# Input transfers cut at shifted columns, casts reordered, and TensorE's opening passes fed from a built-in constant

## The chip, the cores and the metric

One core of a Trainium2 chip runs the whole kernel. The metric is the device time of one launch in microseconds, and less is better. The times before are the median of 3 runs; the profile is one further execution, recorded by the hardware profiler.

## What is computed

The kernel is one block of a small vision transformer: patch embedding, a layer norm with attention of 16 heads, and a layer norm with a feed-forward layer whose weights are rounded to -1, 0 and 1. Only the first step, the embedding, is touched by the change. In the reference it is:

```python
# x: (16, 3, 96, 96); W: (256, 768); b: (256,); cls_token: (1, 1, 256); pos_embed: (1, 37, 256)
patches = x.reshape(B, C, nph, PATCH, npw, PATCH).transpose(0, 2, 4, 1, 3, 5).reshape(B, 36, 768)
proj = jnp.einsum('bnd,ed->bne', patches, W) + b
out = jnp.concatenate([cls, proj], axis=1) + pos_embed
...
h = _L0_tok_ref(x, ...)
h = h + _L0_attn_ref(_layernorm(h, axis=-1), ...)
h = h + _L0_ffn_ref(_layernorm(h, axis=-1), ...)
```

There are 16 images of 37 tokens, 592 tokens in all, each of width 256.

## The kernel before

**Tiles.** The 592 tokens are five token tiles (`TILES`): four of 128 and one of 80. The contraction over 768 patch elements is six blocks of 128 (`KP = 6`), called k = 0 to 5. For each k one matrix of 128 partitions by 848 columns holds the embedding weights (columns 0 to 255, `DIM`) and the tokens' patch elements (columns 256 to 847). Six transfers of 424 KB each (L260), issued one behind the other by SyncE, bring them into `xw_sb`. Behind them on the same queue stand `first_sb` (bias, class token and positions), `wv`, and the other weights.

**Precision in two parts.** A float32 product is made from float32r parts: `hi` is the value cast, `lo` is the value less `hi`. ScalarE makes `hi` (L453, `inputs_hi`), except for the weights of k = 0, which VectorE casts (L615); VectorE makes `lo` (L611, `inputs_lo`). Each of the two counts its finished pieces in a semaphore, `xwh_done` for `hi` and `xw_ready` for `lo`. TensorE adds three products for each token tile and k (L876, `embed`, parts 0, 1 and 2): token hi by weight hi, token hi by weight lo, token lo by weight hi. That makes 5 x 6 x 3 = 90 matmuls, here called passes, each of 256 columns. A 91st to 95th pass (L956), one for each token tile, adds `first` (bias, class token and positions) by a one-hot matrix, and closes the tile with `emb_done`.

**Order on TensorE.** It first multiplies a tile of ones that VectorE fills (L601) with itself: 7 matmuls of 128 columns (`WARM`, L921), which the trace shows as 14 instructions. Then it takes k = 0 for all five token tiles part by part, then k = 1 and 2 in the same way, then k = 3 for token tiles 0 to 2. The rest follows tile by tile (`embed_rest`, L946): token tile 0 with k = 4 and 5 and its pass of L956, tile 1 the same, tile 2 the same, tiles 3 and 4 from k = 3 on. In the middle of tile 4 stands `transposes(0)` (L888) of the first normalised token tile, and behind it `values` (L913), whose first matmul begins where the embedding ends.

**Order on VectorE.** Ones; then two copies that make the one-hot matrix (L605), which wait for a pattern of GpSimd; then the weights of k = 0 (L615); then the `lo` pieces in the order of k, those of k = 0 to 3 in two pieces each (256 weight columns and 592 token columns), k = 4 whole, k = 5 cut at column 384 (`PIECE`) with `first` (L626) between its two pieces. Then come the statistics of token tile 0 (L641, L644, L647), and those of tile 1 mixed with the refinement of the inverse root for tile 0 (L657, L660) and its normalisation (L665). The inverse root itself is GpSimd's (L321).

The order written out for TensorE ahead of `values`:

```python
            for i in range(NT - 1):
                finish(embed_rest(i))
            rest = embed_rest(NT - 1)
            some(rest, 1)
            pe.wait_ge(consts_ready, 1)
            transposes(0)
            finish(rest)
```

Of the kernel before, what the change touches and what calls it, by code (L numbers as in the profile page):

```python
# [22 lines left out]
F32 = mybir.dt.float32  # L23
# [38 lines left out]
PIECE = DIM + 128  # L62

EARLY = 4
# [14 lines left out]
def vit_block(nc, xw, wqk, wv, wo, w1, w2, bias_cols, bias_rows, first_rows, out):  # L79
    with ExitStack() as ctx:  # L80
# [42 lines left out]
        xw_sb, xw_hi, xw_lo = (a[:, :].rearrange("p (k n) -> p k n", k=KP) for a in (xw_sb, xw_hi, xw_lo))  # L123
# [73 lines left out]
        ld_xw = [sem(f"ld_xw{k}") for k in range(KP)]  # L197
# [60 lines left out]
        def _(sp):  # L258
            for k in range(KP):
                sp.dma_start(xw_sb[:, k, :], xw[k]).then_inc(ld_xw[k], 16)  # L260
# [164 lines left out]
        def _(act):  # L425
# [25 lines left out]
            def inputs_hi(k, a, b):  # L451
                act.wait_ge(ld_xw[k], 16)
                act.activation(xw_hi[:, k, a:b], xw_sb[:, k, a:b], ACT.Copy).then_inc(xwh_done, 1)  # L453

            inputs_hi(0, DIM, PIECE)
            inputs_hi(0, PIECE, XWC)
            for k in range(1, KP - 1):
                inputs_hi(k, 0, XWC)
            inputs_hi(KP - 1, 0, PIECE)
            inputs_hi(KP - 1, PIECE, XWC)  # L460
# [139 lines left out]
        def _(dve):  # L600
            dve.memset(ones[:, :], 1.0).then_inc(ones_ready, 1)  # L601

            dve.wait_ge(rows_of_ready, 4)
# [4 lines left out]
            def inputs_lo(k, his, a, b):  # L608
                if his:
                    dve.wait_ge(xwh_done, his)  # L610
                dve.tensor_tensor(xw_lo[:, k, a:b], xw_sb[:, k, a:b], xw_hi[:, k, a:b].bitcast(F32),  # L611
                                  ALU.subtract).then_inc(xw_ready, 1)

            dve.wait_ge(ld_xw[0], 16)
            dve.tensor_copy(xw_hi[:, 0, 0:DIM], xw_sb[:, 0, 0:DIM]).then_inc(weights0_done, 1)  # L615
            dve.wait_ge(weights0_done, 1)
            inputs_lo(0, 0, 0, DIM)
            inputs_lo(0, 2, DIM, XWC)
            for k in range(1, EARLY):
                inputs_lo(k, k + 2, 0, DIM)  # L620
                inputs_lo(k, k + 2, DIM, XWC)
            for k in range(EARLY, KP - 1):
                inputs_lo(k, k + 2, 0, XWC)
            inputs_lo(KP - 1, KP + 1, 0, PIECE)
# [3 lines left out]
            inputs_lo(KP - 1, KP + 2, PIECE, XWC)  # L628
# [71 lines left out]
            together(variance0(0))  # L700
            together(variance0(1), refine0(0))
# [162 lines left out]
        def _(pe):  # L864
# [54 lines left out]
            pe.wait_ge(ones_ready, 1)  # L919
            for _ in range(WARM):  # L920
                mm(B[7][:, 0:128], ones[:, :], ones[:, :], start=True, stop=True)  # L921
            pe.wait_ge(weights0_done, 1)
            pe.wait_ge(xwh_done, 1)
            embed(0, 0, (0,))
            pe.wait_ge(xwh_done, 2)
            for i in range(1, NT):
                embed(i, 0, (0,))
            pe.wait_ge(xw_ready, 1)
            for i in range(NT):
                embed(i, 0, (1,))  # L930
            pe.wait_ge(xw_ready, 2)
            for i in range(NT):
                embed(i, 0, (2,))
            for k in range(1, EARLY):
                tiles = range(NT if k < EARLY - 1 else LATE)
                pe.wait_ge(xwh_done, k + 2)
                for i in tiles:
                    embed(i, k, (0,))
                pe.wait_ge(xw_ready, 2 * k + 1)
                for i in tiles:  # L940
                    embed(i, k, (1,))
                pe.wait_ge(xw_ready, 2 * k + 2)
                for i in tiles:
                    embed(i, k, (2,))

            def embed_rest(i):  # L946
                t, n = TILES[i]
                for k in range(EARLY if i < LATE else EARLY - 1, KP):
                    if i == 0 or (i == 1 and k == KP - 1):
                        pe.wait_ge(xw_ready, EARLY + k + 1 + i)  # L950
# [269 lines left out]
```

## Time and profile before

| | us |
|---|---|
| median of 3 runs | 118.87 |
| lowest and highest run | 118.61, 119.21 |
| the profiled execution's own time | 119.06 |
| its span from first to last instruction | 117.3 |

The profiled execution's own time is 1.76 us above its span, and 0.19 us above the median. TensorE is busy for 113.3 us of the span (97%), VectorE for 84.7, ScalarE for 66.3 and GpSimd for 63.5. In the profile PE is TensorE's matmuls, PEld its weight loads, DVE VectorE, ACT ScalarE, POOL GpSimd and SPq the queue that issues transfers. Times of a row count from the start of the span.

### The profile page before, as it was taken

The page shows a single profiled execution, that of the slowest core. Times are in us where ns is not written, and L with a number is a line of the kernel's source. Part 1 is how long each engine was busy: PE and PEld are TensorE (multiplying, and loading weights), DVE is VectorE, ACT ScalarE, POOL GpSimd, SP SyncE. Part 2 cuts the span into 40 slices and gives each one's busy share as a digit, 9 for nine tenths or more (in the row PEclk, how much of TensorE's full clock was granted, in tenths as well). Part 3 has the DMA queues.
Part 4 walks back from the last instruction along what each step waited for, and adds up shares of the span by engine and source line. Part 5 has one row for each costly group of instructions (what it writes and reads, how often), then busy time and mean ns, then how long its engine had stood idle before and what let it go on. Part 6 is the DMA issues. An engine that isn't in the chain of part 4 may idle for free.

```text
span 117.3 us, 4230 instructions
## 1 busy us (share of the span) xinstructions
PE 113.3 (97%) x1735; PEld 105.9 (90%) x1735; DVE 84.7 (72%) x219; ACT 66.3 (57%) x147; POOL 63.5 (54%) x92
## 2 busy tenths in 40 slices
PE   6999999999999999999999999999999999999991
PEld 6989998779878999999999999999999999999990
DVE  0849879659969757879797979787967889134282
ACT  4538844877236545767676766456230139976640
POOL 6100193799144465669876989937002146999000
PEclk9999999999999999999999999999999999999999
DMA  3999999997745530000000000000000000000014
GB/s 106 308 371 403 414 417 443 404 341 161 160 120 127 130 92 0 6 6 0 6 6 0 6 0 6 6 0 8 0 6 0 0 6 0 0 0 0 8 45 162
DMA packets 3947, 12.52 MB, mean 107 GB/s; under 512 B 914, under 2 KB 1545, under 8 KB 3416
## 3 DMA queue, kind: packets, MB, share of 16 engines
q1 hardware_dynamic: 3634, 11.70, 28.8%
q10 hardware_dynamic: 294, 0.55, 2.1%
q8 instruction: 14, 0.23, 0.8%
q14 instruction: 5, 0.04, 0.1%
HBM read 9.21 MB, written 0.61 MB: 84 GB/s over the span
## 4 chain that ended last, share of the span: by engine, by line
PE 87%; DMA 5%; DVE 3%; ACT 1%; SPq 1%; issue 0%; DVEq 0%
PE bank L1009 24%; PE bank L1085 12%; PE bank L913 12%; PE bank L1135 8%; PE bank L1150 8%; PE bank L1064 7%; PE bank L1047 5%; DMA xw_sb<-in_xw 5%; PE bank L1033 5%; PE bank L876 4%; DVE xw_lo L611 3%; PE bank L888 2%; ACT xw_hi L453 1%; DVE late L856 1%; SPq L260 1%; PE bank L956 1%
## 5 line engine op out<-in xcount | busy, mean ns | idle before, releaser
L1009 PE MATMUL bank<-xn_hi,wqk_hi 128*128 128x288 f32 (+1 forms) x64 | 20.5, 321 | 0.0
L321 POOL TENSOR_TENSOR rs<-ve,power 128x1 f32<-128x1 f32 (+1 forms) x10 | 6.0, 605 | 26.4 <-DVE ve L647 26.4
L1009 PE MATMUL bank<-xn_lo,wqk_hi 128*128 128x288 f32 (+1 forms) x64 | 19.1, 299 | 0.0
L1009 PE MATMUL bank<-xn_hi,wqk_lo 128*128 128x288 f32 (+1 forms) x64 | 19.0, 297 | 0.0
L367 POOL TENSOR_TENSOR probs<-probs,rinv 128x296 f32<-128x296 f32 x16 | 12.6, 790 | 7.3 <-DVE rinv L789 7.0
L362 POOL TENSOR_TENSOR SM<-SM,top 128x296 f32<-128x296 f32 x16 | 10.6, 683 | 5.4 <-DVE top L778 5.4
L1009 PEld LDWEIGHTS bank<-xn_hi,wqk_hi 128*128 128x128 f32 x64 | 12.0, 188 | 0.8 <-DVE xn_lo L685 0.2
L338 POOL TENSOR_TENSOR wqk_lo<-wqk_sb,wqk_hi 128x512 fp32r<-128x512 f32 x8 | 10.3, 1287 | 4.3 <-ACT wqk_hi L523 4.1
L504 ACT ACTIVATE z_hi<-bank,cols 128x296 fp32r<-128x296 f32 x16 | 7.2, 504 | 8.6 <-PE bank L1064 8.6
L1009 PEld LDWEIGHTS bank<-xn_lo,wqk_hi 128*128 128x128 f32 x64 | 12.0, 188 | 0.0
L1009 PEld LDWEIGHTS bank<-xn_hi,wqk_lo 128*128 128x128 f32 x64 | 12.0, 188 | 0.0
L913 PE MATMUL bank<-wv_split,xn_hi 128*128 128x512 f32 (+1 forms) x40 | 12.0, 401 | 0.0
L741 DVE TENSOR_SCALAR qk<-bank,cols 128x296 f32<-128x296 f32 x16 | 8.0, 502 | 5.5 <-PE bank L1009 5.3
L1085 PE MATMUL bank<-wo_hi,z_hi 128*128 128x256 f32 (+1 forms) x40 | 11.7, 293 | 0.0
L1085 PE MATMUL bank<-wo_lo,z_hi 128*128 128x256 f32 (+1 forms) x40 | 11.2, 281 | 0.0
L1085 PE MATMUL bank<-wo_hi,z_lo 128*128 128x256 f32 (+1 forms) x40 | 11.2, 280 | 0.0
L497 ACT ACTIVATE qk<-bank,cols 128x288 f32<-128x288 f32 x16 | 8.0, 502 | 5.5 <-PE bank L1009 4.3
L414 ACT ACTIVATE late<-bank,cols 128x256 f32<-128x256 f32 (+1 forms) x16 | 8.2, 511 | 4.6 <-PE bank L1135 4.0
L1150 PE MATMUL bank<-w2q,h_hi 128*128 128x256 f32 (+1 forms) x40 | 10.0, 283 | 0.0
L1150 PE MATMUL bank<-w2q,h_lo 128*128 128x256 f32 (+1 forms) x40 | 9.9, 280 | 0.0
L596 DVE TENSOR_TENSOR h_lo<-late,h_hi 128x336 fp32r<-128x336 f32 x8 | 4.5, 568 | 7.3 <-ACT h_hi L422 7.3
L1064 PEld LDWEIGHTS bank<-PT,Vc 37*64 37x64 f32 x512 | 8.2, 134 | 1.3 <-issue 1.0
(94 smaller groups left out, 321.3 us busy)
## 6 DMA issues: line engine op xcount, KB each, us to landing
xw_sb<-in_xw SPq DMA_DIRECT2D x6, 424.0 KB, 6.1
w_sb<-in_w SPq DMA_DIRECT2D x2, 1024.0 KB, 12.1
wqk_sb<-in_wqk SPq DMA_DIRECT2D x1, 1536.0 KB, 16.4
Vc<-Vt SPq DMA_DIRECT2D x11, 128.0 KB
wv_sb<-in_wv SPq DMA_DIRECT2D x2, 512.0 KB, 8.2
wo_sb<-in_wo SPq DMA_DIRECT2D x1, 1024.0 KB, 20.0
wqk_sb<-in_wqk SPq DMA_DIRECT2D x1, 512.0 KB, 8.9
out<-late SPq DMA_DIRECT2D x4, 128.0 KB, 1.7
```

What stands on the lines that cost most here:

```text
L338: pool.tensor_tensor(wqk_lo[par][:, :], src, wqk_hi[par][:, :].bitcast(F32), ALU.subtract).then_inc(wq_ready, 1)
L362: pool.tensor_tensor(d, d, each(top[:, h, :]), ALU.subtract).then_inc(sub_ready, 1)
L367: pool.tensor_tensor(d, d, each(rinv[:, h, :]), ALU.mult).then_inc(p_ready, 1)
L414: act.activation(hr[n % RELUS][:, 0:t1 - t0], U_BANK[n % 3][:, 0:t1 - t0], ACT.Relu, bias=cols[:, 24 + f:25 + f]).then_inc(relu_done, 1)
L497: act.activation(patches(QT[:, c * HALF:(c + 1) * HALF]), J_BANK[c][:, 0:BLOCKS * (SEQ - 1)].rearrange("p (m s) -> p m s", m=BLOCKS), ACT. ...
L741: dve.tensor_scalar(KT[:, c * HALF:(c + 1) * HALF], J_BANK[c][:, 0:HALF], cols_of(1, j), None, ALU.add).then_inc(k_ready, 1)
L913: last = mm(V_BANK[at][0:n, :], a[:, k, t:t + n], b[:, k, c], start=(m == 0 and k == 0), stop=(m == 2 and k == KD - 1))
L1009: last = mm(dst, a[:, w], src, start=(m == 0), stop=(m == len(terms) - 1))
L1064: last = mm(Z_BANK[part][64 * h:64 * h + 64, c], Vc[at, b, d:d + 64], PT[at, h, c], start=True, stop=True)
L1085: last = mm(O_BANK[i][0:n, 0:DIM], a[:, tok], b[:, w], start=(j == 0 and m == 0), stop=(j == PAIRS - 1 and m == 2))
L1135: last = mm(U_BANK[n % 3][:, 0:t1 - t0], w1q[:, k * FF + f * 128:k * FF + f * 128 + 128], b[:, k, t0:t1], start=(m == 0), stop=(m == len(t ...
L1150: last = mm(D_BANK[i][0:n, 0:DIM], a[:, f, t:t + n], w2q[:, f * DIM:(f + 1) * DIM], start=(f == 0 and m == 0), stop=(f == FT - 1 and m == 1))
```

## The change

The six matrices are written in the chip's memory one behind the other as 5088 columns, and these are cut into seven transfers (`PARTS`) with borders 512 columns into each matrix (`CUT = DIM + 256`). Part 0 is 512 columns (256 KB): the weights and token tiles 0 and 1 of k = 0. Parts 1 to 5 are 848 columns (424 KB) each: token tiles 2 to 4 of k - 1, then the weights and tiles 0 and 1 of k. Part 6 is the last 336 columns (168 KB): tiles 2 to 4 of k = 5. The casts follow: part 0 in two pieces on each engine, part 1 in two, parts 2 to 5 whole on ScalarE, part 2 in two on VectorE, parts 3 to 6 whole.

On TensorE, k = 0 to 3 now go first through token tiles 0 and 1 (parts 0, 1, 2), then through the others. The opening passes multiply the constant 1.0 that the program's own start has in place, read as 128 by 128, so they wait for no instruction of VectorE. On VectorE the copies of the one-hot matrix move from the front to behind the first four `lo` pieces, and the `lo` piece of part 6 moves behind the statistics of token tile 0; token tile 2 waits for it ahead of k = 5. `ones` is still filled, for a later matmul.

```diff
--- before.py
+++ after.py
@@ -59,7 +59,10 @@
 
 FIRST = SEQ + 2
 
-PIECE = DIM + 128
+CUT = DIM + 256
+
+PARTS = [(0, CUT)] + [(k * (TOKENS + DIM) + CUT, (k + 1) * (TOKENS + DIM) + CUT) for k in range(KP - 1)] + [
+    ((KP - 1) * (TOKENS + DIM) + CUT, KP * (TOKENS + DIM))]
 
 EARLY = 4
 
...
@@ -256,8 +260,8 @@
 
         @block.sync
         def _(sp):
-            for k in range(KP):
-                sp.dma_start(xw_sb[:, k, :], xw[k]).then_inc(ld_xw[k], 16)
+            for n, (a, b) in enumerate(PARTS):
+                sp.dma_start(xw_in[:, a:b], xw[128 * a:128 * b].rearrange("(p c) -> p c", p=128)).then_inc(ld_xw[n], 16)
             sp.dma_start(first_sb[:, :], first_rows).then_inc(ld_small, 16)
             for k in range(KD):
                 sp.dma_start(wv_sb[:, k, :], wv[:, k, :]).then_inc(ld_wv[k], 16)
@@ -448,16 +452,15 @@
                 act.wait_ge(v_done, at + 1)
                 act.activation(Vt[0:n, i, half * 512:half * 512 + 512], V_BANK[at][0:n, :], ACT.Copy).then_inc(v_ready, 1)
 
-            def inputs_hi(k, a, b):
-                act.wait_ge(ld_xw[k], 16)
-                act.activation(xw_hi[:, k, a:b], xw_sb[:, k, a:b], ACT.Copy).then_inc(xwh_done, 1)
-
-            inputs_hi(0, DIM, PIECE)
-            inputs_hi(0, PIECE, XWC)
-            for k in range(1, KP - 1):
-                inputs_hi(k, 0, XWC)
-            inputs_hi(KP - 1, 0, PIECE)
-            inputs_hi(KP - 1, PIECE, XWC)
+            def inputs_hi(n, a, b):
+                act.wait_ge(ld_xw[n], 16)
+                act.activation(xw_his[:, a:b], xw_in[:, a:b], ACT.Copy).then_inc(xwh_done, 1)
+
+            inputs_hi(0, DIM, CUT)
+            inputs_hi(1, CUT, XWC)
+            inputs_hi(1, XWC, XWC + CUT)
+            for n in range(2, KP + 1):
+                inputs_hi(n, *PARTS[n])
             act.wait_ge(ld_small, 16)
             act.wait_ge(filled, 5)
             act.activation(first[0:FIRST, :], first_sb[:, :], ACT.Copy).then_inc(fh_done, 1)
@@ -600,32 +603,31 @@
         def _(dve):
             dve.memset(ones[:, :], 1.0).then_inc(ones_ready, 1)
 
+            def inputs_lo(his, a, b):
+                if his:
+                    dve.wait_ge(xwh_done, his)
+                dve.tensor_tensor(xw_los[:, a:b], xw_in[:, a:b], xw_his[:, a:b].bitcast(F32),
+                                  ALU.subtract).then_inc(xw_ready, 1)
+
+            dve.wait_ge(ld_xw[0], 16)
+            dve.tensor_copy(xw_his[:, 0:DIM], xw_in[:, 0:DIM]).then_inc(weights0_done, 1)
+            dve.wait_ge(weights0_done, 1)
+            inputs_lo(0, 0, DIM)
+            inputs_lo(1, DIM, CUT)
+            inputs_lo(2, CUT, XWC)
+            inputs_lo(3, XWC, XWC + CUT)
             dve.wait_ge(rows_of_ready, 4)
             for part in range(2):
                 dve.tensor_copy(onehot[64 * part:64 * part + 64, :].rearrange("p (m s) -> p m s", m=IMAGES),
                                 rows_of[:, :].unsqueeze(1).broadcast_to([64, IMAGES, SEQ])).then_inc(onehot_ready, 1)
 
-            def inputs_lo(k, his, a, b):
-                if his:
-                    dve.wait_ge(xwh_done, his)
-                dve.tensor_tensor(xw_lo[:, k, a:b], xw_sb[:, k, a:b], xw_hi[:, k, a:b].bitcast(F32),
-                                  ALU.subtract).then_inc(xw_ready, 1)
-
-            dve.wait_ge(ld_xw[0], 16)
-            dve.tensor_copy(xw_hi[:, 0, 0:DIM], xw_sb[:, 0, 0:DIM]).then_inc(weights0_done, 1)
-            dve.wait_ge(weights0_done, 1)
-            inputs_lo(0, 0, 0, DIM)
-            inputs_lo(0, 2, DIM, XWC)
-            for k in range(1, EARLY):
-                inputs_lo(k, k + 2, 0, DIM)
-                inputs_lo(k, k + 2, DIM, XWC)
-            for k in range(EARLY, KP - 1):
-                inputs_lo(k, k + 2, 0, XWC)
-            inputs_lo(KP - 1, KP + 1, 0, PIECE)
+            inputs_lo(4, XWC + CUT, 2 * XWC)
+            inputs_lo(4, 2 * XWC, 2 * XWC + CUT)
+            for n in range(3, KP):
+                inputs_lo(n + 2, *PARTS[n])
             dve.wait_ge(fh_done, 1)
             dve.tensor_tensor(first[64:64 + FIRST, :], first_sb[:, :], first[0:FIRST, :].bitcast(F32),
                               ALU.subtract).then_inc(first_ready, 1)
-            inputs_lo(KP - 1, KP + 2, PIECE, XWC)
 
             def values_weights_lo(half):
                 c = slice(half * 512, half * 512 + 512)
@@ -698,6 +700,7 @@
                                   apply_absolute_value=True).then_inc(abs_done, 1)
 
             together(variance0(0))
+            inputs_lo(KP + 2, *PARTS[KP])
             together(variance0(1), refine0(0))
             together(refine0(1))
             transposed_lo(0)
@@ -916,38 +919,36 @@
                             last.then_inc(v_done, 1)
                         yield
 
-            pe.wait_ge(ones_ready, 1)
+            warm = nc.const_aps.tensor(1.0, [128, 128], F32)
             for _ in range(WARM):
-                mm(B[7][:, 0:128], ones[:, :], ones[:, :], start=True, stop=True)
+                mm(B[7][:, 0:128], warm, warm, start=True, stop=True)
             pe.wait_ge(weights0_done, 1)
-            pe.wait_ge(xwh_done, 1)
-            embed(0, 0, (0,))
-            pe.wait_ge(xwh_done, 2)
-            for i in range(1, NT):
-                embed(i, 0, (0,))
-            pe.wait_ge(xw_ready, 1)
-            for i in range(NT):
-                embed(i, 0, (1,))
-            pe.wait_ge(xw_ready, 2)
-            for i in range(NT):
-                embed(i, 0, (2,))
-            for k in range(1, EARLY):
-                tiles = range(NT if k < EARLY - 1 else LATE)
-                pe.wait_ge(xwh_done, k + 2)
+            for k in range(EARLY):
+                pe.wait_ge(xwh_done, k + 2 if k else 1)
+                for i in range(2):
+                    embed(i, k, (0,))
+                pe.wait_ge(xw_ready, (1, 4, 6, 7)[k])
+                for i in range(2):
+                    embed(i, k, (1,))
+                if k == 0:
+                    pe.wait_ge(xw_ready, 2)
+                for i in range(2):
+                    embed(i, k, (2,))
+                tiles = range(2, NT if k < EARLY - 1 else LATE)
+                pe.wait_ge(xwh_done, k + 3 if k else 2)
                 for i in tiles:
-                    embed(i, k, (0,))
-                pe.wait_ge(xw_ready, 2 * k + 1)
-                for i in tiles:
-                    embed(i, k, (1,))
-                pe.wait_ge(xw_ready, 2 * k + 2)
+                    embed(i, k, (0, 1))
+                pe.wait_ge(xw_ready, (3, 5, 7, 8)[k])
                 for i in tiles:
                     embed(i, k, (2,))
 
             def embed_rest(i):
                 t, n = TILES[i]
                 for k in range(EARLY if i < LATE else EARLY - 1, KP):
-                    if i == 0 or (i == 1 and k == KP - 1):
-                        pe.wait_ge(xw_ready, EARLY + k + 1 + i)
+                    if i == 0:
+                        pe.wait_ge(xw_ready, k + 4)
+                    if i == 2 and k == KP - 1:
+                        pe.wait_ge(xw_ready, k + 5)
                     embed(i, k, (0, 1, 2))
                     yield
                 if i == 0:
@@ -1095,6 +1096,7 @@
                         next(passes)
                 scores(j)
                 if j == 0:
+                    pe.wait_ge(ones_ready, 1)
                     pe.wait_ge(abs_done, 2)
                     pe.wait_ge(v_ready, 7)
                     mm(TOTAL, ones[:, :], absum[:, :], start=True, stop=True).then_inc(total_done, 1)
@@ -1195,10 +1197,11 @@
     tok[:, 1:] = p
     xt = tok.reshape(TOKENS, PATCH_DIM).T.reshape(KP, 128, TOKENS)
     wt = g["L0_tok_W"].T.reshape(KP, 128, DIM)
+    flat = np.concatenate([wt, xt], 2).transpose(1, 0, 2).reshape(128, KP * (TOKENS + DIM))
     wq, wk, wvt = (g[f"L0_attn_W_{n}"].reshape(HEADS * HEAD_DIM, DIM).T for n in "QKV")
     wqk = np.stack([a.reshape(KD, 128, PAIRS, 128) for a in (wq, wk)], 3)
     arrays = {
-        "xw": np.ascontiguousarray(np.concatenate([wt, xt], 2)),
+        "xw": np.concatenate([flat[:, a:b].ravel() for a, b in PARTS]),
         "wqk": np.ascontiguousarray(wqk.transpose(1, 2, 0, 3, 4)).reshape(128, PAIRS * KD * 256),
         "wv": two(wvt, FF),
         "wo": two(g["L0_attn_W_O"].transpose(0, 2, 1).reshape(HEADS * HEAD_DIM, DIM), DIM).reshape(128, PAIRS * DIM),
```

## Rows read from the trace of the kernel before

**Rows 1.** Windows: busy us (and instructions) of each engine, clock, DMA share, GB/s.

```profile
core 0: us, PE busy (x) PEld busy (x) DVE busy (x) ACT busy (x) POOL busy (x), PEclk, DMA share, GB/s
0.80:4.28 3.48, 3.16 (x14) 3.06 (x15) 1.47 (x5) 1.74 (x3) 2.15 (x12) 1.00 0.71 243
4.28:8.33 4.05, 4.05 (x31) 3.70 (x30) 2.26 (x4) 2.03 (x3) 0.00 (x0) 1.00 0.92 312
8.33:8.51 0.18, 0.01 (x1) 0.00 (x0) 0.02 (x1) 0.13 (x1) 0.00 (x0) 1.00 0.99 396
8.51:12.66 4.15, 4.06 (x30) 3.76 (x30) 4.07 (x8) 3.64 (x6) 0.00 (x0) 1.00 1.02 410
...
14.26:17.30 3.04, 3.04 (x28) 3.04 (x27) 2.12 (x10) 1.39 (x4) 3.04 (x4) 1.00 1.01 408
17.30:26.71 9.41, 9.41 (x47) 7.33 (x46) 6.89 (x26) 6.76 (x16) 6.68 (x9) 1.00 1.02 388
26.71:117.30 90.59, 87.97 (x1580) 83.50 (x1579) 66.39 (x166) 49.58 (x117) 51.31 (x65) 1.00 0.14 34
```

**Rows 2.** The chain that ended last, up to 17 us: start, us, what.

```profile
1.71 5.82 DMA xw_sb<-in_xw
7.55 0.92 ACT xw_hi L453
8.49 3.19 DVE xw_lo L611 x5
11.73 1.09 PE bank L876 x6
12.82 0.23 PE bank L956
...
16.43 0.22 PE bank L888 x2
```

**Rows 3.** TensorE in order of time: start, us, ..., count, idle before it.

```profile
1.12 3.35 PE L921 MATMUL bank<-ones 128*128 128x128 f32 x14 [1.12 <-DVE ones L601]
4.28 1.12 PE L876 MATMUL bank<-xw_hi 128*128 128x256 f32 x5
5.24 0.75 PE L876 MATMUL bank<-xw_lo,xw_hi 128*128 128x256 f32 x5
5.83 0.75 PE L876 MATMUL bank<-xw_hi,xw_lo 128*128 128x256 f32 x5
6.42 0.74 PE L876 MATMUL bank<-xw_hi 128*128 128x256 f32 x5
8.51 0.87 PE L876 MATMUL bank<-xw_hi 128*128 128x256 f32 x5 [0.18 <-ACT xw_hi L453]
12.66 0.39 PE L956 MATMUL bank<-first,onehot 128*128 128x256 f32 x1
14.26 0.28 PE L876 MATMUL bank<-xw_hi 128*128 128x256 f32 x1
16.26 0.38 PE L888 MATMUL bank<-ident,xn 128*128 128x128 f32 x2
17.30 0.62 PE L913 MATMUL bank<-wv_split,xn_hi 128*128 128x512 f32 x2
21.65 0.20 PEld L888 LDWEIGHTS bank<-ident,xn 128*128 128x128 f32 x2 [0.25 <-ACT xn L438]
```

**Rows 4.** ScalarE in order of time, same columns.

```profile
3.83 0.79 ACT L453 ACTIVATE xw_hi<-xw_sb 128x128 fp32r<-128x128 f32 x2 [1.75 <-DMA xw_sb<-in_xw]
4.92 0.91 ACT L453 ACTIVATE xw_hi<-xw_sb 128x848 fp32r<-128x848 f32 x1 [0.30 <-DMA xw_sb<-in_xw]
7.55 0.91 ACT L453 ACTIVATE xw_hi<-xw_sb 128x848 fp32r<-128x848 f32 x1 [1.71 <-DMA xw_sb<-in_xw]
8.64 1.96 ACT L453 ACTIVATE xw_hi<-xw_sb 128x848 fp32r<-128x848 f32 x2 [0.18 <-DMA xw_sb<-in_xw]
10.85 1.01 ACT L453 ACTIVATE xw_hi<-xw_sb 128x384 fp32r<-128x384 f32 x2 [0.25 <-DMA xw_sb<-in_xw]
```

**Rows 5.** VectorE in order of time, same columns.

```profile
2.88 1.02 DVE L605 CAST onehot<-rows_of 64x592 fp32r<-64x592 f32 x2 [1.82 <-POOL rows_of L299]
3.93 0.29 DVE L615 CAST xw_hi<-xw_sb 128x256 fp32r<-128x256 f32 x1
12.19 0.42 DVE L626 TENSOR_TENSOR first<-first_sb,first 39x256 fp32r<-39x256 f32 x1
12.64 0.64 DVE L611 TENSOR_TENSOR xw_lo<-xw_sb,xw_hi 128x464 fp32r<-128x464 f32 x1
13.20 0.42 DVE L641 BATCH_NORM_STATS2 stat<-bank 128x6 f32<-128x256 f32 x1
13.87 0.16 DVE L647 TENSOR_SCALAR ve<-mv 128x1 f32<-128x1 f32 x1
15.27 0.54 DVE L665 TENSOR_SCALAR xn<-bank,mv,rt 128x256 f32<-128x256 f32 x1
```

**Rows 6.** Groups of one shape, 0 to 17.3 us: busy, mean ns.

```profile
L453 ACT ACTIVATE xw_hi<-xw_sb 128x128 fp32r<-128x128 f32 x1 | 0.3, 309 | 1.7 <-DMA xw_sb<-in_xw 1.7
L453 ACT ACTIVATE xw_hi<-xw_sb 128x384 fp32r<-128x384 f32 x1 | 0.5, 526 | 0.2 <-DMA xw_sb<-in_xw 0.2
L453 ACT ACTIVATE xw_hi<-xw_sb 128x848 fp32r<-128x848 f32 x4 | 3.7, 913 | 2.3 <-DMA xw_sb<-in_xw 2.2
L611 DVE TENSOR_TENSOR xw_lo<-xw_sb,xw_hi 128x256 fp32r<-128x256 f32 x4 | 1.7, 425 | 2.0 <-ACT xw_hi L453 2.0
L611 DVE TENSOR_TENSOR xw_lo<-xw_sb,xw_hi 128x384 fp32r<-128x384 f32 x1 | 0.6, 551 | 0.0
L611 DVE TENSOR_TENSOR xw_lo<-xw_sb,xw_hi 128x848 fp32r<-128x848 f32 x1 | 1.0, 1041 | 0.0
L876 PEld LDWEIGHTS bank<-xw_lo,xw_hi 128*128 128x128 f32 x24 | 3.8, 189 | 0.0
L921 PEld LDWEIGHTS bank<-ones 128*128 128x128 f32 x14 | 3.1, 330 | 1.1 <-DVE ones L601 1.1
```

More of the change, by code:

```diff
@@ L122, in vit_block @@
             [("h_lo", [128, FT * TOKENS], F32R)])
-        xw_sb, xw_hi, xw_lo = (a[:, :].rearrange("p (k n) -> p k n", k=KP) for a in (xw_sb, xw_hi, xw_lo))
+        xw_in, xw_his, xw_los = xw_sb[:, :], xw_hi[:, :], xw_lo[:, :]
+        xw_hi, xw_lo = (a[:, :].rearrange("p (k n) -> p k n", k=KP) for a in (xw_hi, xw_lo))
         Vc = Vc[:, :].rearrange("p (b n) -> p b n", n=FF)
@@ L194, in vit_block @@
         D_BANK = [B[0], B[1], B[2], B[3], B[5]]
-        ld_xw = [sem(f"ld_xw{k}") for k in range(KP)]
+        ld_xw = [sem(f"ld_xw{n}") for n in range(len(PARTS))]
         ld_small, ld_cols, ld_rows = sem("ld_small"), sem("ld_cols"), sem("ld_rows")
```

## Prediction, made before the changed kernel was run

> **What bounds the kernel now.** I read the windows first. From 26.71 us on the weight loads and matmuls leave TensorE almost no gap: 87.97 us busy of 90.59 [rows 1]. Nothing of the change lies there, so that stretch can only be shifted. The change lives ahead of 17.30 us, where `values` begins [rows 3], and the question is by how much it moves that point. The matmul column hides small waits, as ends are modelled; the weight loads show them better: 3.76 us of the 4.15 from 8.51, but all 3.04 us of the 3.04 from 14.26 [rows 1].
>
> The chain that ended last says what TensorE waits for [rows 2]: not for its own work but for a transfer that takes until 7.53, then ScalarE's cast, then five `lo` pieces of VectorE, and only from 11.73 for itself. ScalarE's rows give the landings: it waited for each transfer, and started at 3.83, 4.92, 7.55, 8.64, within a cast of 9.6, and 10.85 for the six [rows 4]. All are about 1.05 to 1.1 us apart except the third, which is 2.6 us behind the second. The rate agrees: 312 GB/s from 4.28 to 8.33, 396 to 410 behind it [rows 1]. So in this head the input is what comes late, and TensorE has little slack in either direction.
>
> One pass of 256 columns costs 0.117 us when passes follow each other: groups of five begin at 5.24, 5.83 and 6.42 [rows 3]. The opening passes run slower although they have half the columns: 14 of them fill 1.12 to 4.28, 0.225 us each, with weight loads of 330 ns against 189 ns later [rows 3, 6]. Two transposes of the same 128 float32 columns take 0.22 us together at 16.43 [rows 2], half as much each. So TensorE is at 1.2 GHz there and at 2.4 GHz from about 4.6, although the clock column reads 1.00 in every window, also in the first [rows 1].
>
> **The change part by part, against 17.30 us.**
>
> *Opening passes.* They waited 1.12 us, for VectorE's ones [rows 3]. With the constant they can start with the other engines, at about 0.85. Their 14 x 0.225 = 3.15 us then end at 4.01, 0.27 us earlier than 4.28.
>
> *Part 0.* It is 168 KB smaller. At the 410 GB/s of [rows 1] this is 172,032 B / 410 = 0.42 us, so it lands at 3.41. The weights' cast by VectorE takes 0.29 us [rows 5], ScalarE's 256 columns lie between 309 ns (128 columns) and 526 ns (384), I take 0.41 [rows 6]. Both are done by 3.83, under the opening passes, and TensorE starts embedding at 4.02 instead of 4.28: a gain of 0.26 at this point. By the Trainium skill, "TensorE: Matmul & The Clock Gate", Part 1, the gate opens on a window that doesn't reset with the kernel and so varies from run to run; by it the clock could rise as late as before and the first three passes from 4.02 would run slow, 0.1 us each. That would cost nothing here, because of the wait two paragraphs below.
>
> *Parts 1 to 5.* Each ends 0.42 us earlier in the byte stream than the transfer of the same number before. I keep the gap behind the second, since it may be of the memory side as well as of the order. Landings: 4.50, 7.12, 8.22, 9.2, 10.42. The seventh issue on SyncE costs nothing, since part 6 is issued by about 4 us and the data is the limit.
>
> *TensorE, k = 0 and 1.* Six passes on tiles 0 and 1 until about 4.95 (the second `lo` piece of 256 columns ends at 4.25 + 0.43). Tiles 2 to 4 wait for part 1's first cast: 336 columns, about 0.49 us from 4.51, so 5.02. Nine passes end at 6.1, six of k = 1 at 6.82 (its `lo` of 512 columns, 0.69 us, is ready at 6.31). That is 21 passes, and then part 2 is wanted, which lands at 7.12 and is cast in 0.91 us [rows 6]: TensorE stands still from 6.82 to 8.05, 1.2 us, where before it stood 0.18 [rows 3]. Before, 30 passes were done by then and 31 followed up to 12.66; now 40 follow, or 4.68 us, and the pass of L956 could come at 12.73. The gain of the early start is gone: with finer borders TensorE eats the same bytes sooner and waits at the same gap.
>
> *The one-hot copies.* Their 1.02 us [rows 5] move to 6.3 to 7.3 on VectorE, inside this wait for part 2; they cost nothing. Without that cover they would delay the next `lo` by 1 us.
>
> *The end of the data chain.* Part 5 lands at 10.42, 0.42 earlier, but is cast whole: 0.91 and 1.04 us, where the first piece of the last transfer took 0.53 and 0.55 [rows 6]. So 10.42 + 0.91 = 11.34, + 0.02 + 1.04 = 12.40; VectorE's next instruction starts 0.07 before the end of one before it, as in its rows, and `first` takes 0.42 [rows 5], so 12.75. The pass of L956 of tile 0 starts at 12.80, which was 12.66: +0.14. TensorE's own count above, 12.73, says nearly the same.
>
> *The last piece behind the statistics.* Before, it ran at 12.64, ahead of the statistics, and tile 1 wanted it [rows 5]. Now tile 2 wants it. TensorE from 12.80 has this pass, 7 of tile 1 and 3 of tile 2: 11 x 0.117, so it wants it at 14.09. VectorE: the pass's 0.39 us [rows 3], so statistics from 13.20 (it was 13.20 then too, since the 0.64 us piece stood in front); L647 begins 0.67 later [rows 5] at 13.87, and the piece 0.13 behind it at 14.00. 336 columns lie between 425 ns (256) and 551 ns (384) [rows 6], I take 0.50: done 14.50, TensorE goes on at 14.55. Before, that same pass began at 14.26 [rows 3]. So +0.29 us here, of which 0.46 is TensorE waiting for VectorE. Behind it stand the same 26 passes, all without a gap [rows 1]: `values` begins at 17.30 + 0.29 = 17.59. The refinement for tile 0 waits for GpSimd anyhow, and `xn`, done at 15.81 [rows 5], was wanted at 16.26 [rows 3]; a delay of 0.05 to 0.1 lies under that.
>
> *Behind 17.30.* At 21.68 TensorE waits for a normalised tile that hangs on VectorE's chain, and that chain is shifted by 0.1 to 0.2 only, so some of the 0.29 may come back. I take +0.25 in all. Sum: 119.06 + 0.25 = 119.31 for an execution like the profiled one, which stands 0.19 above the median; for a median **119.1 us**. A difference under 0.5%, 0.6 us, can't be told from no change in this kernel.
>
> **Rivals.**
>
> *The gap goes* (faster). It is one gap, between the second and third landing, while all six transfers were queued; it may belong to that mix of transfers, or not come every time. For it: the stream runs at 410 GB/s behind it [rows 1], and landings without it would be 2.6 - 1.1 = 1.5 us earlier [rows 4]. Against it: nothing in the change alters the rate of the bytes. Then TensorE is bound by itself from 4.02: 61 passes are 7.1 us, plus 0.3 of early waits, 11.45; `first` is ready before that (12.75 - 1.5 = 11.25). The pass of L956 comes 1.3 earlier than in my sum, the wait for the last piece stays, and `values` begins at 16.3: 1.0 earlier than before, so 117.9, and in between if only part of the gap goes.
>
> *The landings don't move up* (slower). Seven transfers, the first in rows of 2 KB, may bring no earlier landing of part 5: 10.85 instead of 10.42. It decides from 0.35 us of lateness on, since nothing between part 5 and the pass of L956 has slack. +0.25 + 0.42: 119.55; with the slowest row group later still, 119.9.
>
> *The clock falls in the new wait* (slower). 1.2 us of rest come at 6.8, some 2.2 us after the clock rose. In this trace no rest of such length is seen in the head, so nothing there excludes it. Passes would cost 0.117 more until it rises again; the opening passes show at least 3.16 us at the low level [rows 1], which is 1.6 us lost: 120.7. The Trainium skill, same page and part, lets the clock fall only after a whole idle window; by it this rival would not occur.
>
> *The change does nothing.* The waits move but the end doesn't: 118.9. It is inside my forecast's own range.
>
> **How the numbers follow.** Forecast 0.62 (118.7 to 119.4), gap gone 0.15, landings not earlier 0.15, clock 0.05, other 0.03. Of the forecast's 0.62 nearly all is within 0.5% of 118.87 (118.28 to 119.46). Of the second about two thirds is faster by more, of the third two thirds slower, and of the rest all slower: faster 0.14, same 0.67, slower 0.19. The likeliest is 119.1. The range reaches from a gap mostly gone (118.1) to late landings (119.8); outside it are the whole gap gone, the clock and the slowest landings.
>
> **What would show it.** Right: L921 starts near 0.85 and L876 near 4.02; ScalarE's first cast at 3.4; TensorE idle over 1 us before about 8; the pass of L956 at 12.7 to 12.9; a wait of about 0.45 us on L611 before 14.6; L913 at 17.5 to 17.7. Wrong: part 2 landing before 6.5, or part 5 not near 10.4; no wait on the last piece; weight loads of 330 ns behind 8 us.

## Result and the profile after

| | before | changed |
|---|---|---|
| median of 22 runs each, us | 119.06 | 119.44 |
| lowest, highest | 118.39, 119.72 | 118.67, 120.37 |
| profiled execution, own time | 119.06 | 118.92 |

The ratio is 1.004, with a 95% interval of 1.0021 to 1.0059: 0.4% slower, about 0.5 us. A second set, `a0_after_again` below, gave 1.0036 (1.001 to 1.0062). The first profile of the changed kernel has 118.92, 0.5 us below the median. ScalarE in order of time (start, us, ..., what it waited for), which answers to [rows 4]:

```profile
3.41 0.42 ACT L457 ACTIVATE xw_hi<-xw_sb 128x256 fp32r<-128x256 f32 x1 [1.32 <-DMA xw_sb<-in_xw]
4.67 1.00 ACT L457 ACTIVATE xw_hi<-xw_sb 128x336 fp32r<-128x336 f32 x2 [0.84 <-DMA xw_sb<-in_xw]
6.24 0.91 ACT L457 ACTIVATE xw_hi<-xw_sb 128x848 fp32r<-128x848 f32 x1 [0.57 <-DMA xw_sb<-in_xw]
7.62 1.96 ACT L457 ACTIVATE xw_hi<-xw_sb 128x848 fp32r<-128x848 f32 x2 [0.47 <-DMA xw_sb<-in_xw]
9.73 1.29 ACT L457 ACTIVATE xw_hi<-xw_sb 128x848 fp32r<-128x848 f32 x2 [0.16 <-DMA xw_sb<-in_xw]
```

Here most of the gap behind the second landing is absent, 1.57 us instead of 2.63, though the next landing is late too (1.38 behind it). In all, part 5 lands at 9.73, 1.12 earlier than the sixth transfer before and 0.69 earlier than forecast. Even so the values begin at 17.12, only 0.18 earlier. TensorE in the same profile:

```profile
3.97 0.72 PE L879 MATMUL bank<-xw_hi 128*128 128x256 f32 x2
12.23 0.38 PE L957 MATMUL bank<-first,onehot 128*128 128x256 f32 x1
13.96 0.19 PEld L879 LDWEIGHTS bank<-xw_hi 128*128 128x128 f32 x1 [0.37 <-DVE xw_lo L609]
17.12 0.62 PE L916 MATMUL bank<-wv_split,xn_hi 128*128 128x512 f32 x2
```

The one-hot pass is 0.43 earlier than in [rows 3], the first pass of tile 2's last block 0.30, the values 0.18. The wait of 0.37 us ahead of 13.96 is for the `lo` piece that was moved behind the statistics.

The second profile, of the same kernel (own time 119.48, near the median of the 22 runs), has the gap. Its lines follow: the chain that ended last, ScalarE, TensorE's weight loads, VectorE, and TensorE's matmuls.

```profile
1.71 5.38 DMA xw_sb<-in_xw
7.12 0.92 ACT xw_hi L457
8.07 4.91 PE bank L879 x39
```

```profile
3.48 0.42 ACT L457 ACTIVATE xw_hi<-xw_sb 128x256 fp32r<-128x256 f32 x1 [1.39 <-DMA xw_sb<-in_xw]
4.60 1.01 ACT L457 ACTIVATE xw_hi<-xw_sb 128x336 fp32r<-128x336 f32 x2 [0.70 <-DMA xw_sb<-in_xw]
7.12 1.96 ACT L457 ACTIVATE xw_hi<-xw_sb 128x848 fp32r<-128x848 f32 x2 [1.51 <-DMA xw_sb<-in_xw]
...
10.31 1.29 ACT L457 ACTIVATE xw_hi<-xw_sb 128x848 fp32r<-128x848 f32 x2 [0.17 <-DMA xw_sb<-in_xw]
```

```profile
8.07 0.19 PEld L879 LDWEIGHTS bank<-xw_hi 128*128 128x128 f32 x1 [1.12 <-ACT xw_hi L457]
12.59 0.19 PEld L879 LDWEIGHTS bank<-xw_hi,xw_lo 128*128 128x128 f32 x1
12.81 0.19 PEld L957 LDWEIGHTS bank<-first,onehot 128*128 128x128 f32 x1
14.54 0.19 PEld L879 LDWEIGHTS bank<-xw_hi 128*128 128x128 f32 x1 [0.37 <-DVE xw_lo L609]
```

```profile
12.34 0.42 DVE L629 TENSOR_TENSOR first<-first_sb,first 39x256 fp32r<-39x256 f32 x1
13.92 0.15 DVE L649 TENSOR_SCALAR ve<-mv 128x1 f32<-128x1 f32 x1
13.99 0.50 DVE L609 TENSOR_TENSOR xw_lo<-xw_sb,xw_hi 128x336 fp32r<-128x336 f32 x1
```

```profile
12.82 0.38 PE L957 MATMUL bank<-first,onehot 128*128 128x256 f32 x1
14.54 0.39 PE L879 MATMUL bank<-xw_hi 128*128 128x256 f32 x1 [0.17 <-DVE xw_lo L609]
14.77 0.28 PE L879 MATMUL bank<-xw_lo,xw_hi 128*128 128x256 f32 x1
17.69 0.63 PE L916 MATMUL bank<-wv_split,xn_hi 128*128 128x512 f32 x2
26.92 0.36 PE L1010 MATMUL bank<-xn_hi,wqk_hi 128*128 128x288 f32 x1
```

The chain runs from the third transfer through one cast into 39 passes of TensorE itself, where [rows 2] had five pieces of VectorE. The weight loads show that VectorE was hardly earlier: `first` was done at 12.76, and the one-hot pass (the one of L957) loaded its weights at 12.81, 0.22 us behind the load before it, where the usual distance is 0.12. Against [rows 3] the one-hot pass is 0.16 later and the values 0.39.

### The profile page after: what moved, and what is told of

It reads as the page before. It is cut to its first block, busy times and chain, and to the rows that moved or that the text cites. A ratio compares the mean times of both kernels' runs of the same rounds, so it can differ in the third digit from the quotient of the medians.

```text
span 117.2 us, 4230 instructions
## 1 busy us (share of the span) xinstructions
PE 113.4 (97%) x1735; PEld 106.1 (91%) x1735; DVE 84.5 (72%) x218; ACT 66.5 (57%) x147; POOL 63.5 (54%) x92
## 4 chain that ended last, share of the span: by engine, by line
PE 86%; DMA 6%; DVE 3%; SPq 2%; ACT 1%; issue 1%; DVEq 0%
PE bank L1010 24%; PE bank L1086 12%; PE bank L916 12%; PE bank L1137 8%; PE bank L1152 8%; PE bank L1065 7%; DMA xw_sb<-in_xw 6%; PE bank L1048 5%; PE bank L1034 5%; PE bank L879 3%; PE bank L891 2%; SPq L264 2%; DVE xw_lo L609 1%; ACT xw_hi L457 1%; DVE late L859 1%
## 5 line engine op out<-in xcount | busy, mean ns | idle before, releaser
L1010 PE MATMUL bank<-xn_hi,wqk_hi 128*128 128x288 f32 (+1 forms) x64 | 20.5, 321 | 0.0
L1010 PE MATMUL bank<-xn_lo,wqk_hi 128*128 128x288 f32 (+1 forms) x64 | 19.1, 299 | 0.0
L1010 PE MATMUL bank<-xn_hi,wqk_lo 128*128 128x288 f32 (+1 forms) x64 | 19.0, 298 | 0.0
L1010 PEld LDWEIGHTS bank<-xn_hi,wqk_hi 128*128 128x128 f32 x64 | 12.0, 188 | 0.8 <-DVE xn_lo L687 0.2
L1010 PEld LDWEIGHTS bank<-xn_lo,wqk_hi 128*128 128x128 f32 x64 | 12.0, 188 | 0.0
L1010 PEld LDWEIGHTS bank<-xn_hi,wqk_lo 128*128 128x128 f32 x64 | 12.0, 188 | 0.0
L407 ACT ACTIVATE xn_hi<-bank 128x256 fp32r<-128x256 f32 (+1 forms) x10 | 3.7, 368 | 10.1 <-PE bank L891 10.1
```

The costliest lines, as they stand in the source:

```text
L1010: last = mm(dst, a[:, w], src, start=(m == 0), stop=(m == len(terms) - 1))
```

## Experiments

All ratios are to the kernel before, measured with it on the same chip; the interval behind a ratio is its 95% interval. Diffs are shortened: lines that only follow from the ones shown are left out.

**The changed kernel once more.**

> The changed kernel once more, as the base of this set. Theory (the last cast behind the statistics makes TensorE wait, and finer transfer borders only move the wait for the input): about 0.3 to 0.5% slower than the kernel before; in the profile TensorE idle 0.3 to 0.5 us ahead of token tile 2's last block, whatever the transfers do. Rival (the transfers at shifted borders land irregularly): the third or fourth landing differs from the first profile of it by over 0.5 us and the start of the values' matmuls follows it.

Measured: 119.69 against 119.25 us, 1.0036 (1.001 to 1.0062). The wait on the last `lo` piece is 0.37 us in both profiles, with the gap and without. So the theory's sign is there. The rival's is there too: the third landing differed from the first profile by 0.9 us, and the values' start followed it by 0.57.

**The last piece ahead of the statistics.**

```diff
+            inputs_lo(KP + 2, *PARTS[KP])
             together(variance0(0))
-            inputs_lo(KP + 2, *PARTS[KP])
```

> The last lo piece goes back ahead of the statistics of tile 0, all else as changed. Theory of the last piece: the wait of 0.37 us in front of tile 2's last block goes, VectorE has 0.5 us idle for it there; 0.3 us (0.25 to 0.3%) faster than the changed kernel, so within 0.15% of the kernel before. Rivals (transfers or opening passes are the cost): at most 0.1% of difference to the changed kernel.

Measured: 119.17 against 119.25, 0.9998 (0.9971 to 1.0024), and 0.38% below the changed kernel of the same set, where 0.25 to 0.3% was expected. No slowdown is left to see with one line moved. TensorE's weight loads:

```profile
14.23 0.19 PEld L879 LDWEIGHTS bank<-xw_hi,xw_lo 128*128 128x128 f32 x1
14.35 0.19 PEld L879 LDWEIGHTS bank<-xw_hi 128*128 128x128 f32 x1
17.93 0.30 PEld L916 LDWEIGHTS bank<-wv_split,xn_lo 128*128 128x128 f32 x2 [0.24 <-DVE xn_lo L687]
```

The load of 14.35 begins tile 2's last block, and no wait is left there. But a new wait of 0.24 us stands behind the embedding, for the `lo` part of the first normalised tile (`xn_lo`). From the one-hot pass to the first matmul of the query and key weights (L1010 in the changed kernel) this profile takes 13.79 us, that of `a0_after_again` 14.10: 0.31 us, or 0.26%, is what the profiles show of the 0.38%.

**The constant alone, on the kernel before.**

```diff
-            pe.wait_ge(ones_ready, 1)
+            warm = nc.const_aps.tensor(1.0, [128, 128], F32)
             for _ in range(WARM):
-                mm(B[7][:, 0:128], ones[:, :], ones[:, :], start=True, stop=True)
+                mm(B[7][:, 0:128], warm, warm, start=True, stop=True)
```

> The kernel before with one edit alone: the opening passes multiply the program's constant. Theory (the opening's start is hidden by the input): no difference over 0.1%, since k = 0 lands at 3.8 and its casts end at 4.2 in any case; opening passes from 0.84, a gap of about 0.25 us before the embedding. Rival (the clock rises later or falls because TensorE rests between opening and embedding): 0.2 to 0.5% slower, with weight loads of 330 ns in the embedding's first passes.

Measured: 1.001 (0.9987 to 1.0032). TensorE in this profile:

```profile
0.84 3.33 PE L921 MATMUL bank<-const-float32-1.0 128*128 128x128 f32 x14 [0.84 <-PEq L1214]
4.29 1.61 PE L876 MATMUL bank<-xw_hi 128*128 128x256 f32 x5
5.70 1.27 PE L876 MATMUL bank<-xw_lo,xw_hi 128*128 128x256 f32 x5
6.77 0.83 PE L876 MATMUL bank<-xw_hi,xw_lo 128*128 128x256 f32 x5
7.44 0.74 PE L876 MATMUL bank<-xw_hi 128*128 128x256 f32 x5
```

The opening begins 0.28 earlier and the embedding at 4.29 as before: nothing gained. The second group of five takes 1.07 us to the third's start, 0.21 a pass, the third group 0.13, against 0.117 later: by this pace the clock reached 2.4 GHz only near 7 here, although the clock column of this profile reads 1.00 throughout. So the rival's sign, slow first passes, is there, but a cost of 0.2% or more isn't seen (the interval reaches to 0.32%). The chain of this profile has no wait for the third transfer at all:

```profile
4.29 8.59 PE bank L876 x60
```

The values still began at 17.36, 0.06 later than before. The slow passes used up the time that TensorE had otherwise stood waiting for the third transfer.

**Six transfers at the old borders, the rest as changed; and the same with the last piece moved back.**

```diff
+SENT = [(k * (TOKENS + DIM), (k + 1) * (TOKENS + DIM)) for k in range(KP)]
...
-            for n, (a, b) in enumerate(PARTS):
+            for n, (a, b) in enumerate(SENT):
...
-            inputs_hi(1, CUT, XWC)
+            inputs_hi(0, CUT, XWC)
...
-                inputs_hi(n, *PARTS[n])
+                inputs_hi(min(n, KP - 1), *PARTS[n])
```

> The changed kernel, but the input in six transfers at the matrix borders again; casts, TensorE's order, constant and last piece as changed. Theory of the last piece: landings each up to 0.42 us later, so embedding starts at 4.2 to 4.3 and the pass with the one-hot matrix 0.2 to 0.4 later: 0.2 to 0.3% slower than the changed kernel, 0.6% slower than the kernel before. Rival (shifted transfers are what costs): 0.3% faster than the changed kernel, equal to the kernel before.

> d_old_borders with the last piece ahead of the statistics: six transfers at the old borders with the new casts, TensorE's new order and the constant. Theory (three separate terms): it lies 0.3 to 0.4% below d_old_borders, so 0.4% above the kernel before, and 0.4% above b_last_piece_first; then the shifted transfers gain 0.4% and the new casts and order cost 0.4%. Rival (the terms don't add, the last piece's wait hides under late input): equal to d_old_borders.

Measured: 1.0077 (1.0049 to 1.0104, seven runs) for the first, 1.0044 (1.0025 to 1.0062) for the second. With the changed kernel and the experiment above this makes a square:

| | last piece behind the statistics | ahead of them |
|---|---|---|
| shifted borders, seven transfers | 1.0040 and 1.0036 | 0.9998 |
| old borders, six transfers | 1.0077 | 1.0044 |

The place of the last piece costs 0.38% in the upper row and 0.33% in the lower; the shifted transfers gain 0.41% and 0.46%. What is left costs 0.44% (the lower right): the new order on TensorE, the new pieces of casts, the one-hot copies in their new place, and the constant, for which alone no difference was measured (`c_before_constant`). Each ratio has an interval of 0.2 to 0.3% to either side, so a single difference is uncertain by 0.3 to 0.4%, and the mean over two rows or two columns by about 0.25%. The means, 0.36% and 0.44%, are clear of that, but how nearly the terms add isn't shown. The last one is seen in the profile of the lower right case (`g_old_borders_piece_first`): ScalarE, VectorE, TensorE's weight loads, and its matmuls.

```profile
10.80 1.28 ACT L459 ACTIVATE xw_hi<-xw_sb 128x848 fp32r<-128x848 f32 x2 [0.31 <-DMA xw_sb<-in_xw]
```

```profile
11.74 1.04 DVE L611 TENSOR_TENSOR xw_lo<-xw_sb,xw_hi 128x848 fp32r<-128x848 f32 x1 [0.18 <-ACT xw_hi L459]
12.82 0.42 DVE L631 TENSOR_TENSOR first<-first_sb,first 39x256 fp32r<-39x256 f32 x1
```

```profile
8.41 0.19 PEld L881 LDWEIGHTS bank<-xw_hi 128*128 128x128 f32 x1 [0.36 <-ACT xw_hi L459]
12.54 0.19 PEld L881 LDWEIGHTS bank<-xw_hi,xw_lo 128*128 128x128 f32 x1
12.84 0.19 PEld L881 LDWEIGHTS bank<-xw_hi 128*128 128x128 f32 x1
13.29 0.19 PEld L959 LDWEIGHTS bank<-first,onehot 128*128 128x128 f32 x1
```

```profile
13.30 0.38 PE L959 MATMUL bank<-first,onehot 128*128 128x256 f32 x1
17.74 0.62 PE L918 MATMUL bank<-wv_split,xn_hi 128*128 128x512 f32 x2
```

The last transfer lands as before (10.80, was 10.85 in [rows 4]) but the one-hot pass comes 0.64 later. Two things are behind this, and they end nearly together. The first is TensorE's own work: only 21 passes were done at 8.41, where before 30 were at 8.51, and 9 x 0.117 = 1.05 us more stands behind the late landing. The 39 passes took 4.70 us where they ran unhindered (`i2_again` below), so by them alone the one-hot pass would have come at 13.11, 0.45 later than before. The second is the cast of part 5, which waits for the last transfer: whole it takes 0.91 us and its `lo` 1.04, where the cut one took 0.53 and 0.55 [rows 6]. The weight loads show TensorE waiting for it, from 12.54 to 12.84 instead of 0.12 us, and the one-hot pass loads its weights when `first`, behind that piece, is done (12.82 + 0.42 = 13.24). This sets the 13.30, 0.19 above TensorE's own count.

**Part 5 cast in two pieces, the wanted one first.**

```diff
-            for n in range(2, KP + 1):
+            for n in range(2, KP - 1):
                 inputs_hi(n, *PARTS[n])
+            inputs_hi(KP - 1, (KP - 1) * XWC, (KP - 1) * XWC + CUT)
+            inputs_hi(KP - 1, (KP - 2) * XWC + CUT, (KP - 1) * XWC)
+            inputs_hi(KP, *PARTS[KP])
```

(VectorE's pieces in the same order; TensorE waits for them ahead of tile 2.)

> On top of b_last_piece_first, part 5 is cast in two pieces on both engines, the 512 columns that tiles 0 and 1 want first. Theory (behind the wait for part 2 the chain of part 5 and TensorE's own work end nearly together): the chain gets 0.3 + 0.35 = 0.65 us shorter, TensorE's own 40 passes from 8.1 then bind, the one-hot pass comes 0.1 to 0.35 us earlier; 0.1 to 0.3% faster than b_last_piece_first and than the kernel before. Rival (something else binds there, such as first): no difference to b_last_piece_first.

Measured: 1.0001 (0.9974 to 1.0029), no difference to `b_last_piece_first`. Its profile has 119.89, 0.7 us above the median, with part 5 landing only at 11.09. The rival that named `first` was put to the test next.

**`first` right behind the wanted piece, and sent ahead of part 5**, on top of the last one. VectorE's half stands behind its wanted piece already.

```diff
             inputs_hi(KP - 1, (KP - 1) * XWC, (KP - 1) * XWC + CUT)
+            act.wait_ge(ld_small, 16)
+            act.wait_ge(filled, 5)
+            act.activation(first[0:FIRST, :], first_sb[:, :], ACT.Copy).then_inc(fh_done, 1)
             inputs_hi(KP - 1, (KP - 2) * XWC + CUT, (KP - 1) * XWC)
             inputs_hi(KP, *PARTS[KP])
-            act.wait_ge(ld_small, 16)
-            act.wait_ge(filled, 5)
-            act.activation(first[0:FIRST, :], first_sb[:, :], ACT.Copy).then_inc(fh_done, 1)
...
             for n, (a, b) in enumerate(PARTS):
+                if n == KP - 1:
+                    sp.dma_start(first_sb[:, :], first_rows).then_inc(ld_small, 16)
...
-            sp.dma_start(first_sb[:, :], first_rows).then_inc(ld_small, 16)
```

> e_part5_in_two with the casts of first taken right behind the wanted piece of part 5, ahead of its other piece and part 6, and first_sb sent ahead of part 5 so that it has landed by then. Theory (in e_part5_in_two the cast of first stood behind 1.3 us of casts that nobody wanted yet and took the gain): VectorE's first begins within 0.1 us of the wanted lo piece, the one-hot pass follows it by 0.5; 0.2 to 0.4% faster than e_part5_in_two. Rival (TensorE's own 40 passes behind the wait for part 2 bind): VectorE's first is early but the one-hot pass follows from TensorE's own work; under 0.15% of difference.

Measured: 0.9976 (0.9949 to 1.0002). It was repeated:

> i_first_behind_wanted once more, unchanged, since its interval just touched 1. Theory (the order of casts at the end of the input decides): 0.1 to 0.4% faster than the kernel before again, one-hot pass at 12.3 to 12.7, last piece done before TensorE wants it. Rival (its first result was chance): ratio 1.000 or above.

Measured: 1.0017 (0.9987 to 1.0048). The two differ by 0.4%, which is at the edge of their intervals, and together they say no change: no version here is shown to beat the kernel before. Chain and weight loads of the repeat:

```profile
6.96 0.92 ACT xw_hi L458
7.92 4.86 PE bank L885 x39
```

```profile
17.53 0.30 PEld L922 LDWEIGHTS bank<-wv_split,xn_lo 128*128 128x128 f32 x2 [0.38 <-DVE xn_lo L692]
```

TensorE runs from 7.92 to the one-hot pass at 12.62 without a wait, 39 passes in 4.70 us: its own work binds here, as the rival said. Behind the embedding (values at 16.96) stands a wait of 0.38 us for `xn_lo`. Such a wait, 0.23 to 0.43 us, is in all six profiles with the new order and the last piece ahead of the statistics, and in none of the other eight. In those six the values begin 4.3 to 4.5 us behind the one-hot pass, with which the first tile's normalisation starts, against 4.6 to 4.9 in the others: part of what is saved in between is given back at this wait.

**SyncE holds everything behind the six transfers until the third has landed**, on the kernel before.

```diff
+            sp.wait_ge(ld_xw[2], 16)
             sp.dma_start(first_sb[:, :], first_rows).then_inc(ld_small, 16)
```

> The kernel before; SyncE waits for the third input transfer before it issues anything behind the six. Theory (the dip of the transfers' rate between 4.3 and 6 us isn't made by what is issued at that time): third landing still at 7.0 to 7.6, total unchanged within 0.2%. Rival (issuing first_sb and wv while the six run makes the dip): third landing near 6.0, ScalarE's third cast at 6.0 to 6.3 and the kernel 0.3 to 0.8% faster.

Measured: 1.000 (0.9978 to 1.0023). ScalarE:

```profile
3.95 0.79 ACT L454 ACTIVATE xw_hi<-xw_sb 128x128 fp32r<-128x128 f32 x2 [1.86 <-DMA xw_sb<-in_xw]
6.35 0.91 ACT L454 ACTIVATE xw_hi<-xw_sb 128x848 fp32r<-128x848 f32 x1 [1.61 <-DMA xw_sb<-in_xw]
7.46 1.96 ACT L454 ACTIVATE xw_hi<-xw_sb 128x848 fp32r<-128x848 f32 x2 [0.20 <-DMA xw_sb<-in_xw]
```

The gap is there, one landing sooner (3.95 to 6.35), with nothing issued behind the six until 7.46. So what SyncE issues at that time isn't needed for it.

**The changed kernel with the tile of ones.**

```diff
-            warm = nc.const_aps.tensor(1.0, [128, 128], F32)
+            pe.wait_ge(ones_ready, 1)
+            warm = ones[:, :]
```

> The changed kernel, but the opening passes multiply the tile of ones and wait for VectorE. Theory: embedding starts at 4.28 instead of 4.0, and TensorE idles 0.25 us less before 8.1; no difference to the changed kernel over 0.15%. Rival (the earlier opening earns time, or costs it by the clock): over 0.2% of difference one way or the other.

Measured: 1.0024 (0.9998 to 1.0051), between the changed kernel's 1.0036 and no difference. The embedding ran from 4.20 instead of 4.04. The interval holds both, so this run doesn't tell which.

**A longer opening**, on `b_last_piece_first`.

```diff
-WARM = 7
+WARM = 9
```

> b_last_piece_first with 9 opening matmuls instead of 7, so the embedding starts near 4.7 instead of 4.1. Theory (the start of the embedding is hidden by the wait for part 2): no difference to b_last_piece_first over 0.15%, TensorE's wait ahead of 8 us shrinks by 0.5 us. Rival (an unbroken opening makes the clock rise earlier and this is worth time): over 0.2% faster. Second rival (the early start is worth its 0.5 us): 0.3 to 0.4% slower.

Measured: 1.0013 (0.9991 to 1.0036), 0.15% above `b_last_piece_first` of another set, at the edge of what was expected and inside both intervals. The embedding starts at 4.67. The profile happened to have a small gap, so it doesn't show the wait shrinking.

**GpSimd takes 672 columns of `lo`, on the kernel before.**

```diff
+            for k, a in ((EARLY - 1, DIM + LATE * 128), (EARLY, PIECE)):
+                pool.wait_ge(xwh_done, k + 2)
+                pool.tensor_tensor(xw_lo[:, k, a:XWC], xw_sb[:, k, a:XWC], xw_hi[:, k, a:XWC].bitcast(F32),
+                                   ALU.subtract).then_inc(xw_helped, 1)
             inverse_root(0, rs0)
```

> The kernel before, with the lo parts of k = 3's tiles 3 and 4 (208 columns) and of k = 4's columns from 384 on (464 columns) moved from VectorE to GpSimd, which does nothing from 3.5 to 14 us. Theory (behind the late third landing the chain through VectorE sets the end of the embedding): VectorE reaches k = 5's first piece without a queue, the one-hot pass comes at 12.3 to 12.4 instead of 12.66, the wait of 0.1 us at tile 1 goes; 0.2 to 0.4% faster than the kernel before. Rival (the late transfers alone set it, or GpSimd takes VectorE's time at shared memory): no difference over 0.1%, or slower.

Measured: 1.005 (1.0023 to 1.0077): the rival, slower. Its profile has 120.28, 0.5 us above the median, and the input lands late in it too (the sixth transfer at 11.23, was 10.85), so not all of its delay is VectorE's. GpSimd in order of time, VectorE's group of 384 columns, then TensorE:

```profile
10.06 0.87 POOL L326 TENSOR_TENSOR xw_lo<-xw_sb,xw_hi 128x208 fp32r<-128x208 f32 x1 [6.58 <-ACT xw_hi L458]
11.12 1.28 POOL L326 TENSOR_TENSOR xw_lo<-xw_sb,xw_hi 128x464 fp32r<-128x464 f32 x1 [0.18 <-ACT xw_hi L458]
```

```profile
L616 DVE TENSOR_TENSOR xw_lo<-xw_sb,xw_hi 128x384 fp32r<-128x384 f32 x3 | 2.9, 1023 | 0.0
```

```profile
12.86 0.39 PE L880 MATMUL bank<-xw_hi 128*128 128x256 f32 x1 [0.83 <-DVE xw_lo L616]
```

A piece of 384 columns took VectorE 551 ns alone [rows 6] and 1023 on average here, 1533 at most. TensorE waits for such a piece.

## Why the prediction was right

*The bound.* Right: the head is set by the input behind a gap. Each landing of the second profile that ScalarE's waits show is within 0.15 us of the one written down (part 2: 7.12, part 5: 10.31, forecast 7.12 and 10.42). That it is so near is in part luck: over the eight profiles with seven transfers part 5 landed between 9.67 and 11.09.

*Opening and part 0.* Right: L924 from 0.84, embedding at 4.04 and 3.97 (4.02), cast at 3.41 and 3.48 (3.41); and worth nothing, by `c_before_constant` and, less sharply, `h_ones`.

*Parts 1 to 5 and the wait.* Right: TensorE stood still for 1.12 us until 8.07 (1.2 until 8.05), and the one-hot pass came at 12.82 (12.80). As forecast, two counts met there: TensorE's own passes, and the chain of part 5, which was 0.1 us late for the one-hot pass's weights. With that chain shortened (`i2_again`) the distance from the end of the wait to the one-hot pass was 4.70 us instead of 4.75, so TensorE's own work was nearly all of it. In the forecast's count two slips cancel: behind 21 passes 39 follow ahead of the one-hot pass, not 40, and the first pass behind a wait takes 0.23 us (8.07 to 8.30 in the second profile), not 0.117. The wait itself is 1.12 us in the weight loads, where before the same column had 0.42 (the 0.18 of [rows 3] is that of the matmuls):

```profile
8.51 0.62 PEld L876 LDWEIGHTS bank<-xw_hi 128*128 128x128 f32 x5 [0.42 <-ACT xw_hi L453]
```

*The last piece.* Right in mechanism: it began at 13.99 (14.00), and TensorE went on at 14.54 (14.55). It waited 0.37 us (0.46, counted from where the next pass would have begun). One moved line takes 0.38% off.

*Where the size was off.* The values began 0.39 later in the second profile (0.29 forecast). The 0.10 is the restart behind the last piece's wait: the forecast let "the same 26 passes" follow in the 3.04 us they took before, but from 14.54 to 17.69 they took 3.15, because the second of them began 0.23 behind the first (14.77), where before it was 0.12. Of the 0.29 the forecast expected 0.04 to come back; 0.02 did: L1010 begins at 26.92, where before it began at 26.55, 0.37 later. So 0.25 was forecast and 0.4 to 0.5 measured. The median of 119.1 lay 0.3 below the measured one; 0.19 of that is that the 22 runs of before have a median of 119.06, the base, against 118.87 for the first three. That under 0.5% couldn't be told from no change was too careful: with 22 runs of each the interval begins at 0.21%.

*The rivals.* A smaller gap is real, but belongs to single executions. In the first profile part 5 landed 0.69 us earlier than forecast, not the 1.5 of the rival, and the values began 0.18 earlier than before. Taken by that share, the rival's price (1.3 off the forecast's 17.59) gives 0.3 earlier than before, so it was about right; part 5's cast chain and then the last piece still bound. Late landings are in neither profile of the changed kernel, but `e_part5_in_two`, with the same transfers, shows them in one execution (11.09). The clock didn't fall in the wait of 1.12 us: the weight loads behind it take 0.19 us each.

*Not settled:* what makes the gap. Nor how the 0.44% of the new order and pieces divides between the 9 passes and the whole cast of part 5: in the one profile of that case both come to about the same time, and no run changed the order alone.

## What to carry to other kernels

Cutting the first input transfer finer starts work sooner, but if a later transfer is late, the work that can be done before it is what counts. Here 9 passes fewer stood ahead of the gap and part 5 was cast whole, and the two together cost about as much as the shifted transfers gained. A piece moved "out of the way" behind a chain of another engine should be dated from the end of that chain, not from its place in the queue: 0.5 us of work in an idle engine became 0.37 us of TensorE's wait. Effects of 0.4% of opposite sign hid in one change, and a two by two set of kernels separated them where no single run would have. A wait costs more than its idle time: the pass behind it took about 0.11 us more than one in a running stream.

## What the runs showed that was not expected

The gap in the input stream (2.2 to 2.7 us between two landings that should be 1.05 to 1.1 apart) stands in 12 of 14 profiles of all kernels, nearly always behind the second transfer, whether six or seven are sent and whether or not more is issued. Part 5 of seven landed between 9.67 and 11.09 (eight profiles), the last of six between 10.62 and 11.23 (six profiles).

The time at which TensorE reaches 2.4 GHz varied between 4.4 and 7.1 us over the profiles and didn't follow the kernel: by the pace of the passes 4.6 in the first profile of before, 7.1 in `c_before_constant`. The Trainium skill, "TensorE: Matmul & The Clock Gate", Part 1, says that the moment varies from run to run; these traces agree.

VectorE's two-input subtraction was held up while GpSimd's ran: 551 ns became up to 1533. How long GpSimd's would take alone no run shows. The Trainium skill, "SBUF — State Buffer", section "SBUF: two separate sides", has the two share a port pair that one holds for its whole instruction, also for a VectorE operation with two SBUF inputs; the 1533 ns beside a GpSimd operation of 1.28 us agrees.
